# Rewriting VectorE's small SBUF-only operations in a fused attention and mixture-of-experts kernel

## The diff under test

In the heads' groups five small operations of VectorE that read and write SBUF alone get another form with the same result: two tensor-scalar and two tensor-tensor operations of the router (`router`, `weights`) become scalar-tensor-tensor operations, where needed with a tile of zeros (`none`) as the third operand; the negation of the maxima (`split_max`) becomes a maximum over an axis of one element with its result negated. The task `weights` moves from place 20 to place 19.

```diff
+    none = sb("none", [P, 2, E])
...
+        dve.memset(none[:], 0.0).then_inc(s_cst, 1)
...
-                link(dve.tensor_scalar(rt[:, 2], rt[:, 0], 1.0, None, ALU.add), 1)
+                link(dve.scalar_tensor_tensor(rt[:, 2], rt[:, 0], 1.0, none[:], ALU.add, ALU.add), 1)
                 link(dve.reciprocal(rt[:, 1], rt[:, 2]), 2)
-                link(dve.tensor_tensor(rt[:, 2], rt[:, 1], eb_sb[:, :].unsqueeze(1).to_broadcast([P, 2, E]), ALU.add), 3)
+                link(dve.scalar_tensor_tensor(rt[:, 2], rt[:, 1], 1.0, eb_sb[:, :].unsqueeze(1).to_broadcast([P, 2, E]),
+                                              ALU.mult, ALU.add), 3)
...
             def weights():
-                link(dve.tensor_tensor(rt[:, 2], mkb[:], rt[:, 1], ALU.mult), 10)
+                link(dve.scalar_tensor_tensor(rt[:, 2], mkb[:], 1.0, rt[:, 1], ALU.mult, ALU.mult), 10)
                 link(dve.tensor_reduce(wk4[:, 0, :, 0:1], rt[:, 2], AX_X, ALU.add), 11)
-                link(dve.tensor_scalar(wk4[:, 1, :, 0:1], wk4[:, 0, :, 0:1], 1e-20, None, ALU.add), 12)
+                link(dve.scalar_tensor_tensor(wk4[:, 1, :, 0:1], wk4[:, 0, :, 0:1], 1e-20, none[:, :, 0:1], ALU.add, ALU.add), 12)
                 link(dve.reciprocal(wk4[:, 2, :, 0:1], wk4[:, 1, :, 0:1]), 13)
...
-                    17: [ranks_of], 20: [weights]}
+                    17: [ranks_of], 19: [weights]}
...
-                dve.tensor_scalar(mb[:, j, 0], mx[:, j], -1.0, None, ALU.mult).then_inc(s_mh, 1)
+                dve.tensor_reduce(mb[:, j, 0], mx[:, j].unsqueeze(2), AX_X, ALU.max, negate=True).then_inc(s_mh, 1)
```

More of the change, by code:

```diff
@@ L703, in vector @@
         dve.wait_ge(s_gate, 4)
-        dve.wait_ge(s_cst, 3)
+        dve.wait_ge(s_cst, 4)
         dve.wait_ge(s_const, 16 * 5)
@@ L882, in tensor @@
         pe.wait_ge(s_const, 16 * 5)
-        pe.wait_ge(s_cst, 5)
+        pe.wait_ge(s_cst, 6)
         last_use = []
```

## What the kernel has to compute

```python
# x: 8 x 512 tokens of 512; everything float32
def attn(x):                      # of the layernorm of x
    q, k, v = x @ Wq.T, x @ Wk.T, x @ Wv.T      # 32 query heads of 16, 8 heads of k and v
    probs = softmax(einsum('bsqhd,bthd->bqhst', qh, kh) / sqrt(16))
    a_dot = einsum('bqhst,bthd->bsqhd', probs, vh)
    sigma_q = elu(q)
    a_mem = sigma_q @ memory / (sigma_q @ memory_norm)
    w = sigmoid(memory_weight)
    return a_dot * (1 - w) + a_mem * w

def ffn(x):                       # of the layernorm of x, 4096 tokens
    scores = sigmoid(x @ router_w.T)            # 16 experts
    _, topk_idx = top_k(scores + e_bias, 4)
    topk_w = take_along_axis(scores, topk_idx)
    topk_w = topk_w / (topk_w.sum(axis=-1, keepdims=True) + 1e-20)
    # sum over the 4 chosen experts of topk_w * down(silu(gate(x)) * up(x)), hidden 192
    # + one shared expert of the same form
    return routed + shared

x = x + attn(layernorm(x))
x = x + ffn(layernorm(x))
```

## The kernel as it stood

| what | value |
|---|---|
| median of the runs | 2069.43 us |
| the profiled execution: time, span | 2067.5 us, 2065.5 us |
| TensorE (PE) busy in the span | 1899.7 us, 92% |
| VectorE (DVE) busy | 1066.1 us, 52% |
| ScalarE (ACT) busy | 984.0 us, 48% |
| GpSimd (POOL) busy | 983.4 us, 48% |
| L847, the maxima `mx` from `ps_max`, 512 of them | 616.0 us, 1220 ns each |
| granted TensorE clock, mean | 0.968 of full speed |
| stretch 700 to 1000 us: PE, DVE, ACT, POOL busy | 285.70, 238.31, 201.92, 184.90 us |
| chain that ended last, by engine | PE 70%, DVE 13%, DMA 4%, POOL 4%, ACT 4% |

### One profiled run, no edit

The page is one execution under the profiler, slowest core; times in us unless marked ns, Lnnn a source line. Parts: engine busy times, 40 slices in busy tenths (PEclk is TensorE's granted clock), DMA queues, the critical chain, the costliest instruction groups (busy, mean ns, idle before and its releaser), DMA issues.

```text
span 2065.5 us, 34997 instructions
## 1 busy us (share of the span) xinstructions
PE 1899.7 (92%) x9240; PEld 976.9 (47%) x9241; DVE 1066.1 (52%) x1995; ACT 984.0 (48%) x1915; POOL 983.4 (48%) x1192
## 2 busy tenths in 40 slices
PE   4499999999999999999999879999999999999983
PEld 3344454445444544454433345555555555555541
DVE  2377778887888778887888124212222222222222
ACT  2157766666666666666777433333333333232310
POOL 3444546665666566655633453233333333333355
PEclk9699999999999999999999889999999999999996
DMA  5323325334433353334433589677777777777788
GB/s 182 89 49 70 83 84 145 100 87 125 143 101 90 123 143 101 94 108 132 118 111 129 176 294 318 139 142 141 144 140 142 141 145 142 142 141 144 148 256 289
DMA packets 159527, 288.70 MB, mean 140 GB/s; under 512 B 29040, under 2 KB 61296, under 8 KB 157360
## 3 DMA queue, kind: packets, MB, share of 16 engines
q0 software_dynamic: 46816, 132.00, 27.9%
q1 hardware_dynamic: 109712, 150.02, 25.9%
q10 hardware_dynamic: 2880, 5.24, 0.7%
HBM read 151.41 MB, written 135.22 MB: 139 GB/s over the span
## 4 chain that ended last, share of the span: by engine, by line
PE 70%; DVE 13%; DMA 4%; POOL 4%; ACT 4%; issue 3%; SPq 1%; DVEq 0%; POOLq 0%
PE ps_gu L1666 20%; PE ps_pv L1031 9%; DVE mx L847 8%; PE ps_exp L1018 7%; PE ps_max L1004 7%; PE ps_y L1685 7%; PE ps_misc L926 4%; PE ps_y L1689 4%; PE ps_x L1645 3%; DMA wts_sb<-sum_rows 2%; ACT prob L658 2%; PE ps_misc L914 2%; PE ps_misc L940 2%; DVE rt L823 1%; PE ps_misc L975 1%
## 5 line engine op out<-in xcount | busy, mean ns | idle before, releaser
L847 DVE TENSOR_REDUCE mx<-ps_max 128x2 f32<-128x1024 f32 x512 | 616.0, 1220 | 162.4 <-PE ps_max L1004 151.5
L658 ACT ACTIVATE prob<-ps_exp 128x512 f32<-128x512 f32 x1024 | 584.9, 598 | 184.6 <-PE ps_exp L1018 165.5
L1400 POOL DMA_INDIRECT sum_rows<-yt,idx x144 | 224.3, 1558 | 478.9 <-ACT yt L1462 443.5
L1018 PE MATMUL ps_exp<-qs,ks 98*128 98x512 bf16 x1024 | 395.5, 387 | 20.6 <-ACT prob L658 16.6
L1666 PE MATMUL ps_gu<-wts_sb,xT 128*128 x1152 | 402.7, 493 | 0.4 <-issue 0.4
L1004 PE MATMUL ps_max<-ks,qs 96*128 96x512 bf16 x1024 | 311.2, 385 | 27.0 <-DVE mx L847 26.9
L1666 PEld LDWEIGHTS ps_gu<-wts_sb,xT 128*128 128x128 f32 x1152 | 207.3, 190 | 169.7 <-issue 55.3
L1546 DVE COPY hT<-ps_h 128x384 f32<-128x384 f32 x88 | 49.1, 558 | 454.4 <-PE ps_h L1675 454.3
L1031 PE MATMUL ps_pv<-prob,vs 128*32 128x512 f32 x2048 | 248.8, 604 | 0.0
L1452 ACT ACTIVATE gs<-ps_gu 128x192 f32<-128x192 f32 x176 | 58.3, 331 | 399.0 <-PE ps_gu L1666 396.4
L1018 PEld LDWEIGHTS ps_exp<-qs,ks 98*128 98x128 bf16 x1024 | 100.4, 98 | 200.5 <-ACT prob L658 85.5
(11 more groups left out here) (159 smaller groups left out, 2146.7 us busy)
## 6 DMA issues: line engine op xcount, KB each, us to landing
xt<-rows_by_expert SPq DMA_DIRECT2D x144, 264.5 KB, 2.8
dnr_sb<-in_dnr SPq DMA_DIRECT2D x144, 128.0 KB
wts_sb<-in_wts POOLq DMA_DIRECT2D x16, 1024.0 KB, 8.5
wts_sb<-sum_rows POOLq DMA_DIRECT2D x32, 512.0 KB, 6.9
qk_parts<-parts POOLq DMA_DIRECT2D x128, 120.0 KB, 3.5
qs<-qk_parts SPq DMA_DIRECT2D x64, 192.0 KB, 3.0
x_sb<-in_x SPq DMA_DIRECT2D x16, 512.0 KB, 4.6
qs<-qk_parts SPq DMA_DIRECT2D x64, 128.0 KB, 3.0
```

The source lines that it names most:

```text
L658: act.activation(prob[:, s, q], ps_exp[:, q % 2], ACT.Exp, scale=SCALE).then_inc(s_exp, 1)
L847: dve.tensor_reduce(mx[:, k % 2, 4 * s + 2 * p:4 * s + 2 * p + 2], ps_max[:, p], AX_X, ALU.max).then_inc(s_maxd, 1)
L1018: pe.matmul(ps_exp[:, q % 2], ks[0:ROWS + MROWS, kk, s * P:(s + 1) * P], qs[0:ROWS + MROWS, kk, q], start=True, stop=True).then_inc(s_sc, 1)
L1400: pool.indirect_dma_start(SUM[i], bass.IndirectOffsetOnAxis(ap=at, axis=0), yt[:, pair.slot(i)], None, compute_op=ALU.add).then_inc(s_add[ ...
```

## A guess before measuring

TensorE was taken as nearly full in the heads' groups (285.70 us busy of 300), idled mostly by VectorE. Expected savings of 18, 4 and 4 us sum to 26 us, giving 2043 us, range 2030 to 2055 us.

## Timing with the edit

Faster: a run takes 1.7% less time than it did.

The kernel after takes 2034.16 us (median of 4 runs, 2032.63 to 2035.86), against 2069.48 us for the kernel before in the same count of runs. The ratio is 0.9825 with a 95% interval of 0.9808 to 0.9842: 35.3 us less, faster. The forecast was 2043 us.

The account below looks back on a forecast made before the run.

Parts of the forecast that it names:

- What the long operations are: VectorE's small operations in the heads' groups: long times (product 3037 ns, negation 678 ns) read as VectorE and GpSimd excluding each other.
- The change gives every such operation a form that I take not to wait: VectorE's small operations: new forms would not wait, removing about 22.7 us at the product and 16.7 us at the negation in 600 us.
- strongest counter: VectorE's scalar-tensor-tensor form waits for GpSimd too, stalls stay, place 19 adds about 0.2 us in 16 periods: 2073 us.
- Moving the weights costs nothing: Weights at place 19: about 1.3 us of VectorE falls behind a head's output, taken up by the buffer, at no cost.
- TensorE's wait for the maxima: Heads' groups: TensorE waited 22.5 us in 11 places for maxima from VectorE; about 18 us expected back.
- The wait for the counts: Heads' groups: TensorE waited 6.4 us in 12 places for the bank that the counts free; about 4 us expected back.
- ScalarE's share: Heads' groups: delays that reach TensorE through ScalarE; about 4 us expected back.
- some 70 us: VectorE's time expected to go over 1100 us, with the router's three others more; most hides behind the double buffer of scores.

## Review

### Why the prediction was right on the time and wrong on the cause

The forecast was 2043 us (2030 to 2055), faster; measured were 2034.16 us. The direction and the range held, the mechanism did so only in part. That the number held was luck: the gain was put down to the new forms, which alone gave none, and it came from the move, which was priced at nothing.

**The main cause is the move of the weights by one place.** A place is one of the 32 numbered points of a period at which an engine's small tasks are hung. At place 20 VectorE's product of the mask and the router's scores stood behind two of GpSimd's tasks: the elu, one subtraction of 1.28 us, and the residual additions, four of about 0.7 us. It took up to 4.2 us for 32 elements per partition. With the move alone and all old forms the kernel took 2037.9 us, which is 30.8 us less than the kernel before measured beside it (2068.72 us); with all new forms and no move it took 2072.48 us. GpSimd's part is shown from its own side: with its additions moved behind the slots (its next task, which has to wait for the weights), and VectorE's program untouched, the kernel took 2040.28 us where the kernel before took 2064.3 us, about two thirds of the gain.

**What the long operations are: right for VectorE.** The prediction read the long times of small operations as VectorE and GpSimd excluding each other. With the new forms alone, the timeline has a product from 390.72 to 395.01 us, and GpSimd's tensor-tensor operations from 391.64 to 395.63 us without a gap. That GpSimd is held up in its turn is not shown: in the kernel before its elu takes 1.25 to 1.45 us in all 32 places, beside a waiting product 1.28 or 1.29 us.

**"The change gives every such operation a form that I take not to wait": this step failed.** It rested mainly on one row, a scalar-tensor-tensor operation of 216 ns, which always runs right behind the negation. In the kernel before the negation took over 0.3 us in 23 of 64 places and this operation in only 2; where there was a wait, the negation had it. The prediction named this as its strongest counter and gave it almost no chance; the 2073 us that it set for it are close to the 2072.48 us of the new forms alone. With the negation made a reduction, the operation behind it became the one that waits (over 0.3 us in 25 of 64 places; 199 ns on average before, 513 ns after), and the reduction never did (157 to 172 ns). The negation and the operation behind it went from 562 + 199 = 761 ns to 168 + 513 = 681 ns: 64 × 80 ns = 5 us off VectorE. None of it was seen in the time: the new forms alone, with the same pair, were no faster. The product in the new form at the old place took 1985 ns on average, in the old form 1964 ns.

The page "SBUF — State Buffer" of the Trainium skill, section "Who interferes with whom", says that a VectorE instruction with two SBUF inputs contends with a GpSimd instruction that reads SBUF, and that `tensor_reduce` never contends on trn2. These runs agree on both: every replacement here but the reduction has two SBUF inputs, the tile of zeros included, and its measured waits are those just given.

**"Moving the weights costs nothing": the term that was mis-sized.** Set at nothing, the move was worth about 31 us. The step counted the 1.3 us of VectorE's own work at each place and not what GpSimd runs at each place. In the kernel before, the elu began 0.6 to 0.7 us after the product (383.75 against 383.04 us, 865.57 against 865.00 us); one place earlier the weights are done before it starts (the product at 384.83 us, the elu at 386.88 us in one period of the kernel after).

**The sum: 26 us forecast, 35.3 us measured.** TensorE's wait for the maxima, 22.5 us before and 2.3 us after (150 to 1200 us), gave 20.2 us where 18 were set. The wait for the counts gave 1.6 us and not 4, because the pair at the negation still waits: in the kernel before, TensorE waited 0.61 us for the counts in periods where the negation lasted about 1 us and 0.23 us in two where it took 0.17 us. ScalarE's share, set at 4 us, gave none (14.9 us before, 15.1 after). Of VectorE's busy time 34 us went (1066.1 to 1032.0 us) and not some 70 us, as the rows of 400 to 1000 us had been stretched over 1100 us, while no product waited behind 940 us, and as the negation's wait only moved. The three terms gave 21.8 us, and the sum had none for the clock. Before, TensorE lost it right behind such a stall; per stretch of 5 us, the columns are the busy time (and count) of PE, PEld, DVE, ACT and POOL, the granted clock, the DMA share and the GB/s:

```profile
380.00:385.00 5.00, 5.00 (x36) 2.24 (x35) 4.96 (x6) 3.51 (x7) 4.98 (x9) 1.00 0.83 159
385.00:390.00 5.00, 2.06 (x10) 0.71 (x9) 4.32 (x6) 2.74 (x6) 3.96 (x9) 0.87 0.20 41
390.00:395.00 5.00, 5.00 (x21) 2.50 (x23) 4.13 (x7) 1.79 (x3) 2.77 (x9) 0.50 0.37 98
395.00:400.00 5.00, 4.76 (x30) 1.43 (x23) 2.48 (x3) 3.20 (x7) 3.78 (x5) 0.94 0.65 221
```

What preceded it is in the timeline of VectorE and of TensorE at that moment:

```profile
383.04 4.09 DVE L823 TENSOR_TENSOR rt<-mkb,rt 128x32 f32<-128x32 bf16 x1
```

```profile
389.62 1.03 PE L1004 MATMUL ps_max<-ks,qs 96*128 96x512 bf16 x2 [2.51 <-DVE mx L847]
390.44 0.63 PE L1018 MATMUL ps_exp<-qs,ks 98*128 98x512 bf16 x1
```

The product of 4.09 us leaves TensorE 2.06 us of work in 5, and the next 5 us run at 0.50, the 1.2 GHz level of the two; a matmul of `ps_exp` takes 630 ns there and 380 ns otherwise. The same happens at 935 to 945 us. But it does not follow every stall: of the eight right behind the weights that left TensorE idle for 2.2 us or more, four had a loss of clock behind them and four, like the next one, had none:

```profile
595.00:600.00 5.00, 2.07 (x12) 1.25 (x12) 4.32 (x7) 2.21 (x5) 3.44 (x10) 1.00 0.04 11
600.00:605.00 5.00, 4.77 (x29) 1.32 (x27) 4.18 (x8) 3.37 (x7) 3.01 (x7) 1.00 0.54 151
```

At the same point of the kernel after, 380 to 400 us, the clock stays at 1.00 in all four stretches:

```profile
385.00:390.00 5.00, 4.57 (x34) 1.92 (x27) 3.95 (x7) 3.67 (x8) 4.98 (x8) 1.00 0.74 165
390.00:395.00 5.00, 5.00 (x34) 1.96 (x31) 3.64 (x8) 3.31 (x7) 3.31 (x12) 1.00 0.32 88
```

The page "TensorE: Matmul & The Clock Gate" of the Trainium skill, in its Part 1 on the clock gate, says that the throttled state is the default and activity releases it; the rows from 380 to 400 us before agree: the clock fell in the stall and came back after work had resumed.

By size, two parts make up the difference. The wait for the maxima over the whole span fell from 26.9 to 5.8 us, 21.1 us. The span's loss by the clock was (1 − 0.968) × 2065.5 = 66.1 us before and (1 − 0.974) × 2032.4 = 52.8 us after, 13.3 us. Together 34.4 us, and the spans differ by 33.1 us. The second part is an account and not an experiment: the third decimal of the clock is worth 2 us, and low stretches fall in idle time too. Only about half of it belongs to the stretch of the stalls. Added up from the record of the clock, the loss from 100 to 1100 us fell from 17.1 to 10.2 us; from 1100 to 1300 us, where no product waits in either kernel, it fell from 13.7 to 6.8 us, and why is open. The clock also varies by itself. With the move alone, two runs at a mean clock of 0.976 took 2032.2 and 2033.2 us, and two at 0.968 and 0.969 took 2044.71 and 2042.61 us. In the kernel after, the clock was 0.66 from 955 to 960 us with TensorE busy all through. So a stall can be followed by a loss of clock, but not every stall has one behind it, and a loss also comes where the modelled busy time shows no stall.

**Left open.** Whether the new forms bring or cost anything at place 19: the move alone gave a ratio of 0.9862 (0.9832 to 0.9893), the whole change 0.9825 (0.9808 to 0.9842), and the intervals overlap. At place 20 they cost 0.2% (0.1 to 0.3%); which of them does so is not known.

### What to carry to other kernels

When a small SBUF-only operation of VectorE lasts some hundred ns to some us, look at what GpSimd runs in the same moments. Here another form with two SBUF inputs did not help. A single-input reduction did not wait, but the operation right behind it took the wait over. Moving the operation by one place in the list, or opening the run of GpSimd's work, is a small edit and worth a run. Before pricing a row that never waits, ask whether something in front of it always waits in its stead, and when parting two pieces of GpSimd's work check who waits for the one that is delayed: here putting only GpSimd's residual additions behind the slots gave 24 us, and putting the elu behind the slots as well cost 16 us, since TensorE waits for the elu's result.

### What the runs showed of the hardware that was not expected

- A scalar-tensor-tensor operation with both tensors in SBUF waits for GpSimd's tensor-tensor work as long as the tensor-tensor form does: 1985 ns and 1964 ns on average at the same place, 4292 and 4235 ns at most.
- VectorE can wait through several of GpSimd's operations: the product of 4.29 us ended at 395.01 us, and three of the four additions take until about 394.94 us (392.87 + 3/4 × 2.76), so it waited out the elu and three additions, and the fourth not. This is no fixed rule: in the kernel before a product that started at 1063.35 us, in the middle of four such additions (1062.68 to 1065.49 us), took 0.18 us.
- The wait can begin ahead of GpSimd's operation as the trace dates it: the product stood from 390.72 us, the elu began at 391.64 us, with GpSimd issuing transfers in between. In the kernel before, a product at 795.45 us took 0.18 us inside such an issue. What holds the first and not the second isn't settled, and the spans of GpSimd are rough.
- One stall of 2.5 us on TensorE, behind 2.06 us of work in 5, was followed by a stretch of 5 us wholly at 1.2 GHz, with part of the stretch on either side of it. By the three stretches' clocks that cost about 3.4 us more (0.13, 0.50 and 0.06 of 5 us), more than the stall itself. Four of the eight such stalls had nothing of the kind behind them.
